# Another order of the steps in the first node stage of a graph and expert kernel

**Profile.** The page is one execution under the profiler, slowest core; times in us unless marked ns, Lnnn a source line. Parts: engine busy times, 40 slices in busy tenths (PEclk is TensorE's granted clock), DMA queues, the critical chain, the costliest instruction groups (busy, mean ns, idle before and its releaser), DMA issues. The chain is left out here.

```text
span 2883.1 us, 43583 instructions
## 1 busy us (share of the span) xinstructions
PE 2206.1 (77%) x11554; PEld 1294.3 (45%) x11554; DVE 1832.8 (64%) x5185; ACT 920.6 (32%) x2016; POOL 1787.5 (62%) x2144
## 2 busy tenths in 40 slices
PE   8999999937777737999978849999997587774000
PEld 3444444425555524666644426666664344442000
DVE  5777776524444439999951115777778477776675
ACT  1111111124445514677773314555554000000000
POOL 4555555566666528888726644777776565564775
PEclk9999999959998968999998979999998699997555
DMA  6655555458888746788749966666773699996998
GB/s 203 225 183 186 188 189 185 157 163 251 258 258 264 230 136 195 239 266 263 241 177 325 355 224 233 212 218 213 219 216 104 184 372 371 346 358 233 374 382 305
DMA packets 361541, 699.30 MB, mean 243 GB/s; under 512 B 51513, under 2 KB 85139, under 8 KB 361297
## 3 DMA queue, kind: packets, MB, share of 16 engines
q1 hardware_dynamic: 239816, 399.95, 40.7%
q0 software_dynamic: 76720, 218.39, 24.4%
q10 hardware_dynamic: 44761, 78.17, 7.6%
HBM read 426.08 MB, written 287.44 MB: 247 GB/s over the span
## 5 line engine op out<-in xcount | busy, mean ns | idle before, releaser
L2079 POOL DMA_INDIRECT xg<-n_rows,ids x219 | 219.7, 1003 | 145.8 <-PE psum L154 55.8
L148 PE MATMUL psum<-wl,xT 128*128 128x512 f32 x632 | 288.8, 600 | 0.0
L148 PE MATMUL psum<-wg,yT 128*128 128x512 f32 x632 | 285.9, 595 | 0.0
L148 PE MATMUL psum<-wr,xT 128*128 128x512 f32 x632 | 284.1, 592 | 0.0
L337 ACT ACTIVATE xb<-xa,xsc 128x512 f32<-128x512 f32 x79 | 64.1, 813 | 480.9 <-POOL xsc L397 480.8
L2251 POOL DMA_INDIRECT q<-slot_outputs,qs x158 | 168.2, 1065 | 75.1 <-issue 47.2
L1654 POOL DMA_INDIRECT slot_tokens<-sl x158 | 167.1, 1058 | 70.2 <-issue 65.5
L384 POOL TENSOR_TENSOR ve<-mv,epst 128x1 f32<-128x1 f32 x79 | 51.1, 647 | 254.2 <-DVE mv L439 254.2
L684 POOL DMA_INDIRECT gl<-xl_rows,idx x118 | 132.6, 1124 | 106.8 <-DVE vv L736 62.7
L154 PE MATMUL psum<-ident,xg 128*128 128x128 f32 x876 | 145.3, 300 | 60.3 <-DVE gT L2194 28.3
L2194 DVE COPY gT<-psum 128x512 f32<-128x512 f32 x219 | 142.5, 685 | 74.4 <-PE psum L154 47.0
(11 more groups left out here) (322 smaller groups left out, 5464.1 us busy)
## 6 DMA issues: line engine op xcount, KB each, us to landing
slot_outputs<-yo ACTq DMA_DIRECT2D x54, 1024.0 KB
x_rows<-x SPq DMA_DIRECT2D x158, 256.0 KB
edge_sums<-eo SPq DMA_DIRECT2D x29, 1056.0 KB
edge_sums<-go SPq DMA_DIRECT2D x29, 1024.0 KB
xT<-in_xTt SPq DMA_DIRECT2D x79, 256.0 KB
xl_rows<-xl SPq DMA_DIRECT2D x79, 256.0 KB
xr_rows<-xr SPq DMA_DIRECT2D x79, 256.0 KB
residual_rows<-xb SPq DMA_DIRECT2D x79, 256.0 KB
```

The costliest lines, as they stand in the source:

```text
L148: last = nc.tensor.matmul(ps, lhs[:, k, :], rhs[:, k, :], start=(k == 0), stop=(k == DK - 1))
L2079: pool.indirect_dma_start(xg[:, t % 8, :], None, XN3, bass.IndirectOffsetOnAxis(ids[:, t:t + 1], 0), bounds_check=NP - 1, oob_is_err=False ...
```

**Starting point.**

| what | value |
|---|---|
| time, median of 3 runs (lowest to highest) | 2883.78 us (2881.46 to 2884.40) |
| the profiled execution's own time, its span | 2884.82 us, 2883.1 us |
| first and last start of `listed_part` (L1183), 79 tiles | 1075.5 us, 1451.8 us |
| busy in the 60 us from 1180 us: TensorE, VectorE, ScalarE, GpSimd | 56.34, 60.00, 44.45, 49.65 us |
| mean of `routed` (L1247) from 1100 to 1440 us | 915 ns |
| mean of `listed_part` (L1183), twice as many elements | 667 ns |

**Computes.**

```python
x = x + _L0_gnn_ref(_layernorm(x), edge_index, W_l, W_r, att, bias)   # ... returns elu(out) + x
x = x + _L0_ffn_ref(_layernorm(x)[None], Wr, br, W1, b1, W2, b2)[0]
x = x + _L1_gnn_ref(_layernorm(x), edge_index, W, b)
...
# _L0_ffn_ref: the best of 8 experts, 512 -> 32 -> 512
router_logits = xf @ Wr + br
topk_logits, topk_idx = jax.lax.top_k(router_logits, 1)
topk_gates = jax.nn.softmax(topk_logits, axis=1)
for e in range(8):
    h = jax.nn.relu(xf @ W1[e] + b1[e])
    oe = h @ W2[e] + b2[e]
    out = out + jnp.where((topk_idx[:, 0] == e)[:, None], topk_gates[:, 0:1] * oe, 0.0)
```

**Change tried.** The lists of steps of four engines are written in another order. On VectorE the two products `listed_part` and `self_part` come first in a round, then `hidden` and `add_experts`, which read PSUM, then the small steps of the router, and at the end `positive`, `negative` (both one tile sooner) and `routed`; the group steps `slopes`, `shifts` and `shifts_up` have a lag larger by one. On GpSimd `average` and `minus_mean1` are one tile sooner. On TensorE `up` and `down` stand ahead of the two turns. On ScalarE `exp_of` and `spread1` are one tile sooner, and `copy1` stands ahead of `copy_h`. No instruction and no wait of a step is altered.

```diff
@@ gpsimd
-                tiles_in_turn(NT, ((3, average), (9, pairwise(root1)), (6, pairwise(minus_mean1)), (15, fourwise(minus_mean2)),
+                tiles_in_turn(NT, ((2, average), (9, pairwise(root1)), (5, pairwise(minus_mean1)), (15, fourwise(minus_mean2)),
                                     (20, fourwise(root2)), (1, later_rows)))
@@ vector
                 tiles_in_turn(NT, (
-                    (11, hidden), (5, negative), (0, once(larger, 0)), (21, fourwise(slopes)), (11, best), (2, listed_part),
-                    (0, once(below, 0)), (21, fourwise(shifts)), (11, its_number), (2, self_part),
-                    (0, once(edge_share, 1)), (21, fourwise(shifts_up)), (11, number_f), (4, positive),
-                    (0, once(weight_sum, 1)), (11, one_hot), (0, once(inverse, 1)), (14, add_experts), (11, routed),
-                    (0, once(shares, 1))))
+                    (2, listed_part), (2, self_part), (11, hidden), (0, once(larger, 0)), (14, add_experts), (11, best),
+                    (0, once(below, 0)), (22, fourwise(slopes)), (11, its_number), (0, once(edge_share, 1)),
+                    (22, fourwise(shifts)), (11, number_f), (22, fourwise(shifts_up)), (11, one_hot), (3, positive),
+                    (0, once(weight_sum, 1)), (4, negative), (0, once(inverse, 1)), (11, routed), (0, once(shares, 1))))
@@ tensor
-                tiles_in_turn(NT, ((8, turn1), (9, up), (12, turn_h), (13, down)))
+                tiles_in_turn(NT, ((9, up), (13, down), (8, turn1), (12, turn_h)))
@@ scalar
-                tiles_in_turn(NT, ((4, exp_of), (8, spread1), (0, exp_group), (12, copy_h), (19, spread2), (8, copy1),
+                tiles_in_turn(NT, ((3, exp_of), (7, spread1), (0, exp_group), (8, copy1), (12, copy_h), (19, spread2),
                                    (25, scaled)))
```

**Outcome.** Slower: a run takes 3.7% more time than it did.

The changed kernel takes 2989.61 us (median of 8 runs, 2981.12 to 2996.90) against 2881.97 us (2878.01 to 2888.96) on the same chips: a ratio of 1.0371, 95% interval 1.0354 to 1.0388, so 107.6 us slower. The profiled execution took 2981.55 us (span 2979.8 us), near the lowest of the eight; it is 96.7 us longer than the profiled execution of the kernel before.

The account below looks back on a forecast made before the run. It took VectorE to bound the stage before, and a two-round loop to bind after the change: 47 us lost over about 55 rounds, 5 us won ahead, tail as before. 2884 + 42 = 2926 us, range 2893 to 2948.

Parts of the forecast that it names:

- The main cause: Across VectorE, TensorE and ScalarE: early `add_experts` waits for `scaled` of the round before, closing a two-round loop, 5.6 us a round.
- The step from `hidden` to `add_experts`: First part of the two-round loop, from `hidden` through `scaled` to the next round's `add_experts`: about 7.0 us.
- from `add_experts` to the following `hidden` 4.25: Second part of the two-round loop, on VectorE: 4.25 us, the length VectorE's own round should fall to.
- the stretch of `routed`: On VectorE, `routed` seems to wait for GpSimd's sum: 0.92 us against a base of about 0.4, 0.5 us stall a round.
- the 55 rounds: From the thirteenth tile's `add_experts` to the last products, where the loop was to bind: 55 x 0.85 = 47 us lost.
- The rounds ahead of it win some 0.2 us each: Rounds before the loop binds were to gain some 0.2 us each, 5 us in all.
- TensorE sets the pace as before: In the tail, with little work on VectorE, TensorE was to set the pace as before.
- The 4.8 us a round of before: Round length of the kernel before, 376.3 us for 78 rounds, against which the loop's 5.6 us was set.
- The lap as forecast, 5.62 us: The two-round loop's length per round, 11.25 / 2, written as 5.6 us, 0.8 more than before.

**Why the prediction was right in direction and wrong in size.**

Forecast: 2926 us, 42 us slower. Measured: 107.6 us slower.

**The main cause was named rightly.** The forecast was that the change closes a lap over two rounds: `hidden`, `up`, `down`, `turn1`, `turn_h`, `copy_h`, `spread2`, `scaled`, and by x2's 12 buffers `add_experts` and the next but one `hidden`. The runs show it: with 13 buffers of x2 in the changed kernel, which cut that lap and alter nothing else in the program, it took 2915.7 us, so that the lap, with the fall of the clock that hangs on it, makes about 74 of the 107 us. It needs both halves. With TensorE's old order put back in the changed kernel the loss was 13 us; with TensorE's and ScalarE's new orders in the kernel before, where `add_experts` stays late, it was 32 us. With `add_experts` alone moved later in the changed kernel the wait for `scaled` went as well, but 72 us of loss stayed, as VectorE's own round grew to 5.82 us.

**The step from `hidden` to `add_experts` was sized rightly for the full clock:** forecast 7.0 us, measured 7.1 in the lap from 1199.47 to 1206.57 us. From 1275 to 1296 us, where the clock falls, it was 8.4 to 9.7 us.

**The step that failed first is "from `add_experts` to the following `hidden` 4.25" us.** In the changed kernel's trace, in the rounds at full clock, it was 4.79 to 5.40 us. The 4.25 were the round of before without the stretch of `routed`, a step that GpSimd's sum held up. That stretch did go (0.92 to 0.41 us), as forecast. But the new order has prices of its own, which were put at nothing. The router's small steps, which lay between long steps, now stand next to each other, and each needs the one before; the changed kernel's timeline:

```profile
1309.05 0.16 DVE L1224 MAX8 m<-hb 128x8 f32<-128x8 f32 x1
...
1309.24 0.09 DVE L1229 MATCH_VALUE_LOAD i<-m,hb 128x8 f32 x1
1309.32 0.16 DVE L1229 FIND_INDEX8 i<-m,hb 128x8 uint32<-128x8 f32 x1
1309.52 0.15 DVE L1234 CAST ix<-i 128x1 f32<-128x1 uint32 x1
...
1309.77 0.29 DVE L1241 TENSOR_TENSOR hm<-iota,ix 128x128 f32<-128x128 f32 x1
```

From the start of `best` to that of `one_hot` are 0.72 us. In the kernel before, each of these steps held the next long step up by about 0.08 us only (1246.32 to 1246.40 us for `best`). And GpSimd's sum now holds up `larger`, a step on 32 columns, instead of `routed`: it takes 1.14 us in place of 0.18, once in four rounds. With TensorE's order put back in the changed kernel, where the lap does not bind, VectorE is full again and a round takes 5.14 us, against 4.94 before: the gain that was forecast for VectorE's round did not come. The lap at full clock is 7.1 us and 4.79 to 5.40 us, about 12.2, or 6.1 a round, where 5.6 were forecast; 11 rounds from 1179.45 to 1246.33 us took 6.08 each.

**A term that was left out: the clock.** With the wait in the lap, TensorE waits 1.95 to 2.97 us for `hidden` in about every other round from 1280 to 1480 us, and part of its work runs at the lower of its two clock levels, 1.2 in place of 2.4 GHz (granted clock 0.89 from 1300 to 1360 us). The same eight matmuls, from the changed kernel's timeline:

```profile
1301.25 2.05 PE L148 MATMUL psum<-wc,x1T 128*128 128x264 f32 x8 [0.36 <-ACT x1T L1346]
...
1308.67 3.65 PE L148 MATMUL psum<-wc,x1T 128*128 128x264 f32 x8 [2.68 <-DVE hb L1218]
```

They lie in the lap, so each lap grows by what they grow: four starts of `up` two rounds apart (1273.48, 1287.67, 1301.25, 1315.43) are 13.98 us apart in the mean, 7.0 a round. With extra matmuls in the changed kernel, which kept the granted clock at 1.00, the 55 rounds took 330.0 us in place of 356.7: the clock's share is about 27 us. The Trainium skill, "TensorE: Matmul & The Clock Gate", section "HAM oscillation — how this bites in real kernels", tells of matmuls in short batches between waits for data, where every batch starts at the lower clock. This trace agrees in kind, but its waits are for another engine, and the slow matmuls come in about every other round (3.65 us beside 2.05).

**"The rounds ahead of it win some 0.2 us each" and "TensorE sets the pace as before" in the tail were wrong too.** The stretch ahead cost 9.7 us. VectorE waits for next to nothing there, in either kernel, and its products settle at 5.1 us apart in the mean of four rounds, in place of 4.9; with TensorE's old order put back the stretch still cost 6.6 us. So most of it is VectorE's new order, as in the step that failed first. The tail cost 13.4 us. TensorE does set its pace, but not as before: `up`, now at the head of TensorE's round, waits for ScalarE's `copy1` of the row that was turned at the end of the round before. This second loop was not seen; TensorE was counted as an engine with about 4.5 us of work, and the return from ScalarE was left out. In the changed kernel's tail `up` comes every 5.10 us, and every 4.48 us in the kernel before; two of them from the changed kernel's timeline:

```profile
1562.91 2.05 PE L148 MATMUL psum<-wc,x1T 128*128 128x264 f32 x8 [0.36 <-ACT x1T L1346]
...
1568.01 2.05 PE L148 MATMUL psum<-wc,x1T 128*128 128x264 f32 x8 [0.36 <-ACT x1T L1346]
```

With TensorE's old order put back the tail cost 2.1 us.

**An error that hid part of the miss.** The 4.8 us a round of before are the mean of all 78 rounds; in the 55 rounds that the lap was to bind it was 4.94. The lap as forecast, 5.62 us, would have cost 38 us there and not 47 (the sum also takes 0.85 us a round, where the sentence before it has 0.8).

**The sum again, with the measured terms:** in the stage, 58 us for the lap at full clock (330.0 against 271.8 us for the 55 rounds), 27 us for the clock, 9.7 us ahead and 13.4 us in the tail: 108 us, where the forecast had 47, 0, -5 and 0.

**A theory of the experiments that fell.** TensorE's new order alone in the kernel before was expected to take 2880 to 2905 us. It took 3004.7 us, 120 more than the kernel before. Its loop is not the changed kernel's: ScalarE's old list copies the turned row behind `copy_h`, which waits for TensorE's last step, and a round was 6.57 us. With `copy1` ahead of `copy_h` as well the loss was 32 us.

**What to carry to other kernels.**

When lists of steps are put in another order, follow every wait that goes from one engine to another and back, ring buffers too, and add up each lap with the number of rounds that it covers: the longest lap per round sets the pace where it is longer than the busiest engine's own round. A buffer more, on the ring that closes the lap, is a cheap way to show it. A stall saved on a full engine is worth only what the new neighbours leave of it, and a new wait of TensorE's may cost a second time by the clock.

**What the runs showed of the hardware that was not expected.**

The clock does not follow the busy share alone. With TensorE's new order alone in the kernel before, TensorE was busy for 43.32 of 60 us (1300 to 1360 us), waited 1.83 us in a row in each round of 6.57 us, and its granted clock stayed at 1.00. In the changed kernel it was busy for 48.70 us of the same stretch, with one wait of 2.07 to 2.68 us for `hidden` in two rounds, and the clock was 0.89.

A VectorE step on very few columns can be held as long as one on many: in the changed kernel `larger` on 32 columns ended 0.06 us behind GpSimd's sum (1194.46 and 1194.40 us) and took 1.14 us, six times its 0.18. The Trainium skill, "SBUF — State Buffer", section "🔬 SBUF: two separate sides", states an exclusive lock on a port pair shared by VectorE and GpSimd, held for a whole instruction, which a VectorE step with two SBUF inputs meets when GpSimd reads SBUF. The trace agrees: `hidden`, which reads PSUM, took 0.48 us beside the sum, as in the kernel before, and with 13 buffers of x2 an `add_experts` of 0.68 us (from 1311.72 us) ran within a sum of 1.27 us (from 1311.55 us). In that kernel `larger` took 1.90 us in the mean of 12; one of 2.04 us began 0.70 us ahead of the sum that it ended with, and no run here shows why it did not get through before.
